# Attention with q and k projected ahead of the loop and stacked by transfers

## What was changed

q and k of all heads are projected in the preparation: for each batch two tiles of q and two of k, each of 128 rows (eight heads) by 512 tokens. Their high and low parts are written as rows to memory, and twelve transfers for each pair bring them into its stacks; the first two pairs' stacks are filled in the preparation, the others in the loop, four stacks in turn. The constant rows of the stacks are set once by memsets on VectorE. v is split for all batches in the preparation. The loop loses the projection, the stacking passes and the filling of v, and is written out for all four batches. The transposed x is freed behind the preparation. The core of the diff:

```diff
-    xT, x, ident = M["xT"], M["x"], M["ident"]
+    x, ident = M["x"], M["ident"]
     with Stage(nc, name, under) as keep:
-        wq = [keep.sb(f"wq_{q}", [P, KD, HEADS, 4, HD], F32R) for q in ("hi", "lo")]
-        wk = [keep.sb(f"wk_{q}", [P, KD, HEADS, 4, HD], F32R) for q in ("hi", "lo")]
         wp = [keep.sb(f"wp_{q}", [P, 4, D], F32R) for q in ("hi", "lo")]
-        v_all = keep.sb("v_all", [P, NT, HEADS, HD])
-        neg_q, neg_k, one_k = (keep.sb(n, [P, 1]) for n in ("neg_q", "neg_k", "one_k"))
-        with Stage(nc, name + "w", keep) as s:
-            wv = [s.sb(f"wv_{q}", [P, KD, HEADS, HD], F32R) for q in ("hi", "lo")]
+        vb = keep.sb("v_rows", [P, NT, HEADS, 64], F32R)
+        rows = [[nc.dram_tensor(f"{name}_{w}_{q}", (HEADS * HD, T), F32, kind="Internal").ap() for q in ("hi", "lo")]
+                for w in "qk"]
+        s_wr = [keep.sem(f"qk_rows{b}") for b in range(B)]
+        HALVES = 2
+        TILES = 2 * HALVES
+        EARLY = 2
+        qs = [keep.sb(f"q_stack{j}", [P, 512], F32R) for j in range(4)]
+        ks = [keep.sb(f"k_stack{j}", [P, 512], F32R) for j in range(4)]
+        s_qs, s_ks = ([keep.sem(f"{n}_stack{j}") for j in range(4)] for n in "qk")
+        s_zeros, s_pads = keep.sem("zeros"), keep.sem("pads")
+        def stack(sp, g):
+            b, n, j = g // PAIRS, g % PAIRS, g % 4
+            if n == 0:
+                sp.wait_ge(s_wr[b], 2 * TILES * 16)
+            for stacked, landed, sources in ((qs[j], s_qs[j], (rows[0][0], rows[0][0], rows[0][1])),
+                                             (ks[j], s_ks[j], (rows[1][0], rows[1][1], rows[1][0]))):
+                for a, source in zip((0, 1, 3), sources):
+                    for h in range(2):
+                        at = 64 * h + HD * a
+                        sp.dma_start(stacked[at:at + HD, :].bitcast(F32),
+                                     source[(2 * n + h) * HD:(2 * n + h + 1) * HD, b * L:(b + 1) * L]).then_inc(landed, 16)
+        tiles = [[keep.sb(f"qkT_{q}{j}", [P, L], F32R) for q in ("hi", "lo")] for j in range(2 * TILES)]
+        with turned(nc, M), Stage(nc, name + "w", keep) as s:
+            xT = M["xT"]
+            wq, wk, wv = ([s.sb(f"w{w}_{q}", [P, KD, HEADS, HD], F32R) for q in ("hi", "lo")] for w in "qkv")
+            s_qk, s_qhi, s_qlo = (s.sem(n) for n in ("qk", "qk_hi", "qk_lo"))
...
+            @block.sync
+            def _(sp):
+                for t in range(B * TILES):
+                    b, w, half = t // TILES, t % TILES // HALVES, t % HALVES
+                    if t == TILES:
+                        for g in range(EARLY):
+                            stack(sp, g)
+                    sp.wait_ge(s_qlo, t + 1)
+                    for q in range(2):
+                        sp.dma_start(rows[w][q][half * P:(half + 1) * P, b * L:(b + 1) * L], tiles[t % (2 * TILES)][q][:, :].bitcast(F32))\
+                            .then_inc(s_wr[b], 16)
             @block.gpsimd
             def _(pool):
-                for w in wq + wk:
-                    for k in range(KD):
-                        last = nc.gpsimd.memset(w[:, k, :, 2, :].bitcast(F32), 0.0)
-                last.then_inc(s_zero, 1)
+                nc.gpsimd.memset(vb[:, :, :, 2 * HD:64].bitcast(F32), 1.0).then_inc(s_ones, 1)
...
+                def project(t):
+                    b, w, half = t // TILES, (wq, wk)[t % TILES // HALVES], t % HALVES
+                    for k in range(KD):
+                        last = product(nc, psV[t % 2][:, :],
+                                       [a[:, k, 8 * half:8 * half + 8, :].rearrange("p s d -> p (s d)") for a in w],
+                                       [a[:, k, b * L:(b + 1) * L] for a in xT], k == 0, k == KD - 1)
+                    last.then_inc(s_qk, 1)
+                for t in range(TILES):
+                    if t >= 2:
+                        pe.wait_ge(s_qlo, t - 1)
+                    project(t)
                 for t in range(NT):
                     if t >= 2:
                         pe.wait_ge(s_vout, t - 1)
+                    else:
+                        pe.wait_ge(s_qlo, TILES - 1 + t)
                     for k in range(KD):
                         last = product(nc, psV[t % 2][:, 0:D], [a[:, k, t * P:(t + 1) * P] for a in xT],
                                        [a[:, k, :, :].rearrange("p h d -> p (h d)") for a in wv],
                                        k == 0, k == KD - 1)
                     last.then_inc(s_v, 1)
+                for t in range(TILES, B * TILES):
+                    if t < TILES + 2:
+                        pe.wait_ge(s_vout, NT - 1 + t - TILES)
+                    else:
+                        pe.wait_ge(s_qlo, t - 1)
+                    project(t)
...
                 for k in range(KD):
                     act.wait_ge(s_tw, k + 1)
-                    nc.scalar.activation(values(wv[0], k), columns(k, 2), ACT.Copy)
-                    for w, c in ((wq, 0), (wk, 1)):
-                        for dst in blocks(w[0], k):
-                            last = nc.scalar.activation(dst, columns(k, c), ACT.Copy)
-                    last.then_inc(s_hi, 1)
+                    nc.scalar.activation(pairs(wq[0], k), columns(k, 0), ACT.Copy)
+                    nc.scalar.activation(pairs(wk[0], k), columns(k, 1), ACT.Copy)
+                    nc.scalar.activation(pairs(wv[0], k), columns(k, 2), ACT.Copy).then_inc(s_hi, 1)
+                def hi(t):
+                    act.wait_ge(s_qk, t + 1)
+                    if t >= 2 * TILES:
+                        act.wait_ge(s_wr[t // TILES - 2], 2 * TILES * 16)
+                    nc.scalar.activation(tiles[t % (2 * TILES)][0][:, :], psV[t % 2][:, :], ACT.Copy).then_inc(s_qhi, 1)
                 act.wait_ge(s_tp, 1)
                 nc.scalar.activation(wp[0][:, :, :].rearrange("p m n -> p (m n)"), psP[:, :], ACT.Copy).then_inc(s_hi, 1)
+                for t in range(TILES):
+                    hi(t)
                 for t in range(NT):
                     act.wait_ge(s_v, t + 1)
-                    nc.scalar.activation(v_all[:, t, :, :].rearrange("p h d -> p (h d)"), psV[t % 2][:, 0:D], ACT.Copy)\
-                        .then_inc(s_vout, 1)
+                    nc.scalar.activation(vb[:, t, :, 0:HD], token_rows(t), ACT.Copy).then_inc(s_vhi, 1)
+                for t in range(TILES, B * TILES):
+                    hi(t)
...
+                for j in range(4):
+                    for at in (32, 96):
+                        nc.vector.memset(qs[j][at:at + HD, :].bitcast(F32), 0.0)
+                        last = nc.vector.memset(ks[j][at:at + HD, :].bitcast(F32), 0.0)
+                last.then_inc(s_zeros, 1)
+                dve.wait_ge(s_zeros, 1)
+                for j in range(4):
+                    for at in (32, 96):
+                        last = nc.vector.memset(ks[j][at:at + 2, :].bitcast(F32), 1.0)
+                last.then_inc(s_pads, 1)
...
+                    nc.vector.tensor_tensor(pairs(wq[1], k), columns(k, 0), pairs(wq[0], k), ALU.subtract)
+                    nc.vector.tensor_tensor(pairs(wk[1], k), columns(k, 1), pairs(wk[0], k), ALU.subtract)
+                    nc.vector.tensor_tensor(pairs(wv[1], k), columns(k, 2), pairs(wv[0], k), ALU.subtract).then_inc(s_lo, 1)

...
+                def lo(t):
+                    dve.wait_ge(s_qhi, t + 1)
+                    nc.vector.tensor_tensor(tiles[t % (2 * TILES)][1][:, :], psV[t % 2][:, :], tiles[t % (2 * TILES)][0][:, :],
+                                            ALU.subtract).then_inc(s_qlo, 1)
+                for t in range(TILES):
+                    lo(t)
+                for t in range(NT):
+                    dve.wait_ge(s_vhi, t + 1)
+                    nc.vector.tensor_tensor(vb[:, t, :, HD:2 * HD], token_rows(t), vb[:, t, :, 0:HD], ALU.subtract)\
+                        .then_inc(s_vout, 1)
+                for t in range(TILES, B * TILES):
+                    lo(t)
...
-                with eng.Fori(0, LAST) as b:
+                for b in range(B):
                     for n in ROUND:
                         step(b, n)
-                for n in ROUND:
-                    step(LAST, n)
             block = s.block()
+            @block.sync
+            def _(sp):
+                for g in range(EARLY, B * PAIRS):
+                    if g >= 4:
+                        sp.wait_ge(s_q2, g - 2)
+                        sp.wait_ge(s_st, (g - 3) * UN)
+                    stack(sp, g)
...
-                    if b is not LAST and n in ROUND:
-                        fill(b + 1, n - 3, b * PAIRS + (n + 6), after=b * HEADS + (2 * n - 4))
-                nc.gpsimd.memset(vb[:, :, :, 32:64].bitcast(F32), 1.0)
                 nc.gpsimd.memset(mc[:, :, :, :], 0.0).then_inc(s_zero, 1)
-                for n in range(PAIRS):
-                    fill(0, n, n + 1)
                 whole(pool, step)
...
-                def project(b, n, w, first, last):
...
```

(94 more changed lines are left out.)

## The computation

```python
def _L1_attn_ref(query, key, value, Wqkv, Wproj, bproj):
    x = jnp.transpose(query, (1, 0, 2)).reshape(sq * b, h)
    mixed = (x @ Wqkv.T).reshape(sq, b, nh, 3, hn)
    q, k, v = mixed[..., 0, :], mixed[..., 1, :], mixed[..., 2, :]
    # each as (b * nh, sq, hn)
    attn = softmax(einsum('gqd,gkd->gqk', q, k) / sqrt(hn))
    ctx = einsum('gqk,gkd->gqd', attn, v)        # back to (sq * b, h)
    return ctx @ Wproj.T + bproj
...
x = x + _L1_attn_ref(_layernorm(x), ...)         # fifth of six
```

## Baseline

| | us |
|---|---|
| median of 3 runs | 3024.42 (3020.02 to 3025.51) |
| profiled execution, its own time | 3015.15 |
| profiled execution, span | 3013.4 |
| TensorE matmul busy in the span | 2751.0 (91%) |
| VectorE busy | 2025.6 (67%) |
| GpSimd busy | 1392.9 (46%) |
| ScalarE busy | 1358.7 (45%) |

### Its profile

How to read it: one execution, slowest core, us unless ns; L and a number is a source line. 1 busy time by engine, 2 the same in 40 slices (tenths; PEclk the granted TensorE clock), 3 DMA queues, 4 the chain that set the end, 5 groups by cost and what they waited for, 6 DMA issues and landing times. The chain is left out here.

```text
span 3013.4 us, 47042 instructions
## 1 busy us (share of the span) xinstructions
PE 2751.0 (91%) x14144; PEld 1952.4 (65%) x14144; DVE 2025.6 (67%) x3579; ACT 1358.7 (45%) x3256; POOL 1392.9 (46%) x1434
## 2 busy tenths in 40 slices
PE   5998399999999999589959999997999996999999
PEld 2665267767677777346637888885455553788888
DVE  5322689989989999532246666655788885666665
ACT  2221356655555666412222222224988986222222
POOL 1332266777677677423323131303888885322120
PEclk7999689999999999789979999997999998999999
DMA  6111200000000000331123232210000001223222
GB/s 234 43 44 58 58 14 1 14 15 1 15 14 6 10 14 1 103 126 43 43 71 93 79 91 79 78 46 16 1 1 0 0 0 32 77 79 94 77 76 67
DMA packets 144154, 144.42 MB, mean 48 GB/s; under 512 B 65070, under 2 KB 106575, under 8 KB 143895
## 3 DMA queue, kind: packets, MB, share of 16 engines
q1 hardware_dynamic: 132246, 119.18, 13.0%
q0 software_dynamic: 7488, 18.63, 1.9%
q10 hardware_dynamic: 4224, 4.19, 0.4%
HBM read 126.72 MB, written 17.05 MB: 48 GB/s over the span
## 5 line engine op out<-in xcount | busy, mean ns | idle before, releaser
L1496 POOL TENSOR_TENSOR atm_probs_lo<-atm_probs,atm_probs_hi 128x512 fp32r<-128x512 f32 x256 | 329.4, 1310 | 71.2 <-ACT atm_probs_hi L1616 70.9
L555 POOL TENSOR_TENSOR f_e_g_hi<-f_e_raw_g,zero 128x768 fp32r<-128x768 f32 x16 | 24.5, 1531 | 553.3 <-PE f4x_O L78 243.0
L2127 POOL TENSOR_TENSOR ssmm_mix<-ssmm_decay,ssmm_cb 128x512 f32<-128x512 f32 x128 | 190.6, 1489 | 187.6 <-DVE ssmm_decay L2388 181.8
L2365 DVE SCALAR_TENSOR_TENSOR ssmm_conv<-ssmm_padded,ssm_conv_w_x,ssmm_conv 128x512 f32<-128x512 f32 x198 | 211.0, 1066 | 48.5 <-ACT ssmm_conv L2297 46.2
L1663 DVE TENSOR_REDUCE atm_row_max<-atm_S 128x1 f32<-128x512 f32 x256 | 168.2, 677 | 16.9 <-PE atm_S L1537 16.7
L1615 ACT ACTIVATE atm_probs<-atm_T 128x512 f32<-128x512 f32 x256 | 154.1, 602 | 39.7 <-PE atm_T L1556 38.6
L1616 ACT ACTIVATE atm_probs_hi<-atm_T 128x512 fp32r<-128x512 f32 x256 | 155.1, 606 | 0.0
L2388 DVE TENSOR_TENSOR_SCAN ssmm_decay<-ssmm_ps_decay,head_delta 128x512 f32<-128x512 f32 x128 | 154.9, 1210 | 0.0
L2234 PEld LDWEIGHTS ssmm_ps_y<-ssmm_xdt,ssmm_mix 128*128 128x128 f32 x1024 | 128.0, 196 | 33.2 <-issue 33.1
L610 ACT ACTIVATE f6x_h_hi<-f6x_h 128x512 fp32r<-128x512 f32 x96 | 60.7, 632 | 191.6 <-DVE f6x_h L704 188.2
L610 ACT ACTIVATE f4x_h_hi<-f4x_h 128x512 fp32r<-128x512 f32 x96 | 60.7, 632 | 190.8 <-DVE f4x_h L704 190.8
(11 more groups left out here) (664 smaller groups left out, 8988.0 us busy)
## 6 DMA issues: line engine op xcount, KB each, us to landing
f_lanes<-f_weight_rows SPq DMA_DIRECT2D x128, 192.0 KB, 2.8
f_lanes<-f_weight_rows SPq DMA_DIRECT2D x128, 128.0 KB, 2.8
f_w_g<-in_L_ffn_w_dram SPq DMA_DIRECT2D x16, 512.0 KB, 8.7
f_w_u<-in_L_ffn_w_dram SPq DMA_DIRECT2D x16, 512.0 KB, 9.3
f_w_d<-in_L_ffn_w_dram SPq DMA_DIRECT2D x16, 512.0 KB, 10.1
f_lanes<-f_weight_rows SPq DMA_DIRECT2D x128, 64.0 KB, 2.4
f_e_raw_g<-in_L_ffn_wg_dram SPq DMA_DIRECT2D x32, 192.0 KB, 3.1
f_e_raw_u<-in_L_ffn_wu_dram SPq DMA_DIRECT2D x32, 192.0 KB, 3.7
```

The costliest lines, as they stand in the source:

```text
L1496: nc.gpsimd.tensor_tensor(pr[j][1][:, :], pT[j][:, :], pr[j][0][:, :], ALU.subtract)\
L2127: nc.gpsimd.tensor_tensor(mt[j][:, :, :], lt[j][:, :, :], cb[j][:, :].unsqueeze(1).to_broadcast([P, HG, P]), ALU.mult)\
L2365: nc.vector.scalar_tensor_tensor(acc[j][0:m, :], xr[j][0:m, t:t + L], w[:, col, t], acc[j][0:m, :], ALU.mult, ALU.add).then_inc(s_cv if k ...
```

## Expected

The prediction took TensorE to bound the old loop at 12.8 us a pair. From 3024 us it took 35 (loop) and 8 (run-in), added 32 (preparation): 3013, set to 3011 for a shorter round; range 2984 to 3036, 8 in 10.

## Measured

New time over old: 0.9899, so faster.

| | before | after |
|---|---|---|
| median of 4 runs, us | 3022.22 (3019.45 to 3025.51) | 2995.43 (2988.05 to 2998.03) |
| span of the profiled execution, us | 3013.4 | 2991.2 |
| prediction, us | | 3011, 2984 to 3036 |

The ratio of after to before is 0.9899 (95% interval 0.9883 to 0.9915): 1.0% faster, about 27 us by the medians. The profiled execution of before (3015.15 us) was shorter than its four timed runs, so the spans differ by 22 us only. The head of the page after: span, then busy us, share of the span and count for each engine.

A forecast was written before the change was run, and what follows sets the result against it.

The forecast's parts named there:

- loss in the preparation: Ahead of the attention loop: q and k tiles, value tiles and memsets lengthen the preparation, together 32 us more.
- The loop: Attention loop: a pair of heads takes 11.5 instead of 12.8 us, on 28 pairs, 35 us less.
- The target of 11.5 us: Round expected in the changed loop, read from output products of the last four pairs, which have nothing left to project.
- TensorE bounds the round: Old attention loop: TensorE sets the 12.8 us a pair, as twelve projection matmuls share its queue with the scores.
- That ScalarE and GpSimd hold the new round: Changed loop: ScalarE's exponentials and GpSimd's subtractions remain, the subtractions at 10.8 us for eight; 11.5 us a pair expected.
- The run-in: Start of the loop up to the first T: 19 us shrink to near 11 with ready stacks, 8 us less.
- The q and k tiles: Preparation: 16 tiles of q and k at 1.6 us each, 26 us more.
- The value tiles: Preparation: the 16 value tiles get a subtraction, 2 us more.
- The start of the projections: Preparation: 24 small memsets ahead of VectorE's weight split, less the shorter split, cost 4 us more.
- the price of the 24 memsets: VectorE's preparation: each memset was taken at under half of the 747 ns of a stacking pass.
- The strongest way to the other side, late transfers,: Row writes and stack transfers come late: preparation stalls 10 us, loop round stays 12.3 us, about 3038 us; slower had 0.16.

## Afterwards

### Why the prediction was right, and where its terms were not

The change made the kernel 1.0% faster, 3022.22 to 2995.43 us, inside the forecast range of 2984 to 3036 us and on the forecast side of it. The main cause: with q and k projected ahead of the attention loop a pair's round takes 11.20 instead of 13.11 us, which wins 53.4 us between the first and the last T (the product whose exponentials are taken). In the old loop with the projection, the stacking passes and their waits left out the round fell to 11.46 us, so 1.65 of the 1.91 us are these. The longer preparation less the shorter run-in (from the barrier to the first T) gives back 29.7 us. The forecast was 3011 us. Its structure (win in the loop, win in the run-in, loss in the preparation) held, its terms less so: it had the loop's win 18 us too small and the preparation's loss 7 us too small, and the two partly cancel. That the sum came out within 16 us of the time is in part luck.

**The loop, forecast 35 us, measured 53.4.** This term was mis-sized. The forecast divided the whole of 408 us by 32 pairs and got 12.8 us a round, then took the gain for 28 pairs only. But the last four rounds of before are the short ones, so the others were longer: 13.11 us. The output products in the middle of the old loop show it at once (12.77 and 13.46 us in turn). The target of 11.5 us, read from two of the last rounds, was near the 11.20 us that came. 28 times 1.91 us would be 53.5 us, but that this is the measured 53.4 us to a tenth is partly chance: the 24 full rounds won 45.8 us, the stretch ahead of them 7.0 us though TensorE ran at its lower clock in part of it, and the last rounds 0.6 us.

**"TensorE bounds the round."** This step failed in part: TensorE's queue was one of two things that held the round, and the passes between it, ScalarE and VectorE were the other. With ten of the twelve matmuls taken out of the old loop alone, the round fell by 0.5 us though 2.35 us of TensorE's work had gone; with only the four stacking passes of ScalarE and VectorE cut to 32 of 512 columns it fell by 0.4 us. With both it was 12.34 us, and with everything of q and k out it fell by 1.65 us, to 11.46. The twelve matmuls alone, without passes or waits, bring it back to 12.65 us, with TensorE 98.6% busy; two matmuls with all the passes bring it back to 12.57 us. So either half alone holds the round near 12.6 us, both add about 0.5 us more, and the two matmuls, short passes and waits left in the run with both cuts still cost 0.9 us. The loop written out gave none (13.11 us), and leaving out the filling of v gave 0.16 us. The last 0.10 us was not taken apart, nor were the passes run without any matmul.

**That ScalarE and GpSimd hold the new round** agrees with their busy shares, 96% and 93%, with TensorE at 87%; no run shortened their work, so it is not shown which of the two does.

**The run-in, forecast 8 us less, measured 8.6.** From the loop's first product to the first T it is 10.8 us (2121.9 to 2132.7), forecast 11, instead of 19.4 us (2083.6 to 2103.0). Counted from the last work of the preparation it is 12.8 instead of 22.3 us, 9.5 less. It ran at a granted clock of 0.57 (2120 to 2133 us), against 0.91 before (2083 to 2103).

**The q and k tiles, forecast 26 us, measured 27.4.** They take 7.8 us ahead of the value tiles (2076.6 to 2084.4) and 19.6 us behind them. The value tiles were 1 us slower, forecast 2.

**The start of the projections, forecast 4 us later, measured 10** from the head of the preparation (8.5 us before, 18.6 after). The step that failed is the price of the 24 memsets: 0.48 us each, with gaps 14.3 us of VectorE (2058.2 to 2072.5), where under half of 0.75 us each, 9 us in all, was assumed. Their number and the engine were right, but small memsets were not short: 2 partitions by 512 columns took 0.48 us, as 16 partitions did. Behind them stood a second, unseen limit. With the memsets moved to GpSimd the time stayed (2992.07 us), as VectorE's four fp32 copies of the projection weights, the next work on it, then lasted 16.64 us beside GpSimd's memset and bias addition; with GpSimd put behind the copies they took 0.90 us, TensorE started 4.9 us behind the head of the preparation, and the kernel took 2976.8 us, 0.9870 of before.

**The strongest way to the other side, late transfers,** did not come. The transfers to the stacks landed 1.8 us after issue (median), and the preparation did not stall on its rows: its last q and k tiles came every 1.5 us, where 1.6 us was forecast for the engines alone. The DMA engines were 92% busy all the same, at 342 GB/s, in the last 16 us of the preparation. The 3038 us given for this case is not the sum of its terms, which come to about 3045 us (3024 - 13 - 8 + 32 + 10).

**The copies and GpSimd.** That copies wait for GpSimd agrees with the Trainium skill, SBUF — State Buffer, section "Who interferes with whom": VectorE's copies can enter a mode that needs the port pair shared with GpSimd, and the second to issue blocks fully. The trace of the kernel with the memsets moved agrees: the first copy started 0.04 us behind GpSimd's memset, and the four took 16.64 us instead of 0.90. The memsets on VectorE kept their 0.48 us beside GpSimd's work, which is that section's rule for instructions with at most one SBUF input outside such modes.

### What to carry to other kernels

Read the length of a round from consecutive rounds of the steady stretch, not from a total that holds the short rounds of the end. In a loop where engines hand over to each other, an engine at 97% busy need not be the only bound: taking out most of TensorE's part alone gave 0.54 of 1.91 us here, shortening the passes alone 0.37, and the whole chain (matmuls, the passes on them and their waits) has to go. Where a preparation hangs on VectorE's copies, put long GpSimd work and padding memsets behind them.

### What was not expected of the hardware

- A memset on VectorE of 2 partitions by 512 fp32 columns took as long as one of 16 by 512: 0.485 us each, about 0.6 us start to start (4.88 us for eight).
- Four VectorE copies of 128 by 256 fp32 took 16.64 us beside GpSimd instructions of 6.92 and 8.92 us (the longest copy 8.887 us), and 0.90 us with none beside them. The first of the two GpSimd instructions is a memset, which only writes.
- The loop may hold the same on a small scale: VectorE's scaling of the row maxima, 128 by 8, took 0.175 us at least, 0.544 us in the median and 1.285 us at most. The one of 0.85 us below ended at 2258.55 us, and three GpSimd subtractions that started at 2254.75 ended at 2258.52. No run leaves GpSimd out of the loop, so the cause is not shown.

```profile
2257.70 0.85 DVE L1684 TENSOR_SCALAR atm_neg_max_columns<-atm_row_max 128x8 fp32r<-128x8 f32 x1
...
L1684 DVE TENSOR_SCALAR atm_neg_max_columns<-atm_row_max x32: 175/544/1285, 2128.7 to 2471.0; 128x8 fp32r<-128x8 f32 x32
```

- TensorE's granted clock was 1.00 in the old loop from its first T on (2103 to 2487 us), and 0.59 (between its levels of 1.2 and 2.4 GHz) in an 8 us stretch of the loop with fewer matmuls and short passes; ahead of it TensorE was busy in 4.39 of 5 us. In the changed kernel it fell behind a stretch in which TensorE was busy in 4.52 of 6 us (2114 to 2120 us): it was 0.57 in the run-in, where TensorE was busy in 9.36 of 13 us, and 0.71 in the 16 us behind it. From 2149 to 2485 us it stayed at 1.00, with TensorE at 87%. Windows of the changed kernel, columns as above:

```profile
2120.00:2133.00 13.00, 9.36 (x19) 4.60 (x20) 8.78 (x16) 1.28 (x1) 0.52 (x1) 0.57 0.49 124
2133.00:2149.00 16.00, 15.17 (x48) 5.71 (x46) 12.37 (x18) 12.68 (x25) 12.54 (x11) 0.71 0.09 21
2149.00:2165.00 16.00, 13.95 (x58) 5.67 (x58) 11.60 (x18) 15.82 (x32) 15.02 (x13) 1.00 0.13 30
```
